# First expert layer: weight-buffer numbers of a pair of tiles in one loaded value, and fewer waits on TensorE and ScalarE

**Profiler page.** The page is one execution under the profiler, slowest core; times in us unless marked ns, Lnnn a source line. Parts: engine busy times, 40 slices in busy tenths (PEclk is TensorE's granted clock), DMA queues, the critical chain, the costliest instruction groups (busy, mean ns, idle before and its releaser), DMA issues. The chain is left out here.

```text
span 2808.4 us, 49196 instructions
## 1 busy us (share of the span) xinstructions
PE 2336.4 (83%) x11148; PEld 1750.8 (62%) x11149; DVE 1516.0 (54%) x2976; ACT 1186.8 (42%) x2092; POOL 1215.7 (43%) x1158
## 2 busy tenths in 40 slices
PE   5531888888888845999999999999999996599997
PEld 3320777777777733666666666666666664498997
DVE  5751444444444435666656666665666664444774
ACT  3320444444444423444444444444444443223553
POOL 1674333333333332444444444444444453065565
PEclk7655999999999976999999999999999998599999
DMA  3578777777777752000000000000000002336875
GB/s 131 219 285 301 157 164 164 171 160 168 156 168 164 146 150 91 16 1 16 15 16 15 16 15 16 15 15 1 15 16 15 15 1 92 115 65 164 242 236 138
DMA packets 132222, 285.38 MB, mean 102 GB/s; under 512 B 35216, under 2 KB 39696, under 8 KB 129936
## 3 DMA queue, kind: packets, MB, share of 16 engines
q0 software_dynamic: 43360, 101.25, 18.1%
q1 hardware_dynamic: 80112, 143.75, 15.8%
q10 hardware_dynamic: 8640, 39.33, 4.2%
HBM read 168.82 MB, written 115.43 MB: 101 GB/s over the span
## 5 line engine op out<-in xcount | busy, mean ns | idle before, releaser
L1508 POOL TENSOR_TENSOR X<-X,s_pT 128x512 f32<-128x512 f32 x256 | 322.3, 1290 | 518.8 <-ACT s_pT L1551 518.8
L766 POOL DMA_INDIRECT sum_a<-e_y,e_sidx x146 | 229.4, 1571 | 483.4 <-ACT e_y L813 309.4
L877 DVE TENSOR_TENSOR e_hT_lo<-e_ht,e_hT_hi 128x256 fp32r<-128x256 f32 x146 | 62.0, 425 | 338.4 <-ACT e_hT_hi L808 338.4
L1712 PE MATMUL s_b<-s_pT,kv 128*128 128x512 f32 x512 | 230.2, 592 | 0.0
L1613 DVE TENSOR_REDUCE s_top<-s_a 128x1 f32<-128x512 f32 x256 | 158.9, 682 | 102.8 <-PE s_a L1688 101.0
L813 ACT ACTIVATE e_y<-e_dn,e_meta 128x512 f32 (+1 forms) x146 | 100.6, 689 | 266.5 <-PE e_dn L942 266.5
L927 PE MATMUL e_gu<-e_gw,e_x_hi 128*128 (+1 forms) x584 | 211.3, 362 | 0.0
L928 PE MATMUL e_gu<-e_gw,e_x_hi 128*128 (+1 forms) x584 | 198.2, 339 | 0.0
L929 PE MATMUL e_gu<-e_gw,e_x_lo 128*128 (+1 forms) x584 | 198.0, 339 | 0.0
L1669 PE MATMUL s_a<-s_q,s_wqr 128*128 128x512 f32 x384 | 175.5, 592 | 3.2 <-DVE s_q L1590 1.8
L1504 POOL TENSOR_TENSOR s_s<-s_s,s_pT 128x512 f32<-128x512 f32 x128 | 163.3, 1276 | 22.3 <-POOL s_s L1500 10.0
(11 more groups left out here) (362 smaller groups left out, 6478.1 us busy)
## 6 DMA issues: line engine op xcount, KB each, us to landing
e_x<-slots SPq DMA_DIRECT2D x147, 256.0 KB, 2.6
f_raw_gu<-in_gu_b SPq DMA_DIRECT2D x17, 1408.0 KB, 6.3
e_raw_gu<-in_gu_a ACTq DMA_DIRECT2D x30, 768.0 KB, 5.1
e_raw_dn<-in_dn_a ACTq DMA_DIRECT2D x30, 512.0 KB, 3.7
f_raw_dn<-in_dn_b SPq DMA_DIRECT2D x17, 768.0 KB, 9.6
slots<-a_pad SPq DMA_DIRECT2D x33, 280.0 KB, 4.9
t_acc<-sum_a SPq DMA_DIRECT2D x8, 1024.0 KB, 6.5
s_raw<-in_heads SPq DMA_DIRECT2D x16, 512.0 KB, 3.3
```

Of the source, the lines that this page charges most:

```text
L766: pool.indirect_dma_start(out=accs[s], out_offset=bass.IndirectOffsetOnAxis(ap=sidx[:, s:s + 1], axis=0), in_=y[:, s, :], in_offset=None, ...
L1508: pool.tensor_tensor(rows, rows, y[:, j, :], ALU.add).then_inc(x_r, 1)
L1712: mm = pe.matmul(bp[:, 0, :], kv[:, SJ * b + j, :], pT[:, j, :], start=(j == 0), stop=(j == SJ - 1))
```

**Old kernel.**

- Time, median of 3 runs: 2811.76 us (2806.65 to 2812.66)
- The profiled execution's own time: 2810.5 us
- Its span in the trace: 2808.4 us
- Mean granted clock of TensorE: 0.929 of full speed
- PE busy over the span: 2336.4 us (83%)
- DVE busy: 1516.0 us (54%)
- ACT busy: 1186.8 us (42%)
- POOL busy: 1215.7 us (43%)
- PE busy from 400 to 600 us, inside the first experts: 168.06 of 200 us, granted clock 1.00
- DMA share from 400 to 600 us: 0.77

**Task.**

```python
def _L0_ffn_ref(hidden_states, gate_kernel, gate_proj, up_proj, down_proj):
    TOP_K = 8; NUM_EXPERTS = 32
    x2d = hidden_states.reshape(T, D)
    routing_weights = softmax(x2d @ gate_kernel)
    routing_weights, selected_experts = top_k(routing_weights, TOP_K)
    routing_weights = routing_weights / sum(routing_weights, axis=-1, keepdims=True)
    flat_experts = selected_experts.reshape(-1)
    sort_idx = argsort(flat_experts)
    sorted_inputs = take(x2d, sort_idx // TOP_K, axis=0)
    group_sizes = bincount(flat_experts, length=NUM_EXPERTS)
    w0 = ragged_dot(sorted_inputs, gate_proj, group_sizes)
    w1 = ragged_dot(sorted_inputs, up_proj, group_sizes)
    expert_out = ragged_dot(silu(w0) * w1, down_proj, group_sizes)
    per_token = take(expert_out, argsort(sort_idx), axis=0).reshape(T, TOP_K, D)
    return einsum('BKE,BK->BE', per_token, routing_weights)

x = x + tanh(g_ffn[0]) * _L0_ffn_ref(layernorm(x), ...)
```

**Change tried.** After the table of tiles is made, VectorE makes a second one, `parities`: for each pair p of tiles one number of four bits, the weight buffers of tiles 2p - 2, 2p - 1, 2p and 2p + 1. TensorE loads that one number at the head of each turn of its loop, in place of four experts, and takes the bits out of it with divisions and remainders. In `up` its waits for the low part of the rows and for the weights are left out, in `down` its waits for the down weights and for the result of the tile before; ScalarE's wait for the gate and up product of two tiles earlier is left out in `keep_x`.

```diff
--- before.py
+++ after.py
@@ -133,7 +133,7 @@
 
 
 def first_layer_attention(nc, cst, X, x_in, ctxT_in, wkT_in, bk_in, gamma_in, beta_in, gk_in, slots,
-                          accs, weights, bounds, tabs, K=K1, E=E1):
+                          accs, weights, bounds, tabs, parities, K=K1, E=E1):
 
     with ExitStack() as ctx:
         def mem(name, shape, dt=F32):
@@ -177,6 +177,8 @@
         odd_i, odd = mem("odd_i", [P, 1], I32), mem("odd", [P, 1])
         spare, real, plan, pads = mem("spare", [P, E]), mem("real", [P, E]), mem("plan", [P, 4]), mem("pads", [P, 2])
         past, pastn, beyond = (mem(n, [P, 2, E]) for n in ("past", "pastn", "beyond"))
+        odds, odd_f = mem("odds", [1, 2 * P], I32), mem("odd_f", [1, 2 * P])
+        pair_f, both = mem("pair_f", [1, P]), mem("both", [1, P])
         pad_f, pad_row = mem("pad_f", [P, E]), mem("pad_row", [1, E], I32)
 
         tr = [bank("tr0"), bank("tr1")]
@@ -656,6 +658,17 @@
                 dve.wait_ge(planp_r, 1)
                 step(dve.tensor_copy(tabs[:], planp[0:1, :]))
                 step.settle()
+                step(dve.tensor_scalar(odds[:], tabs[:, 0:2 * P], 1, None, ALU.bitwise_and))
+                step.settle()
+                step(dve.tensor_copy(odd_f[:], odds[:]))
+                step.settle()
+                by_pair = odd_f[:].rearrange("o (p s) -> o p s", s=2)
+                step(dve.scalar_tensor_tensor(pair_f[:], by_pair[:, :, 1], 2.0, by_pair[:, :, 0], ALU.mult, ALU.add))
+                step.settle()
+                step(dve.scalar_tensor_tensor(both[:, 1:P], pair_f[:, 1:P], 4.0, pair_f[:, 0:P - 1], ALU.mult, ALU.add))
+                step.settle()
+                step(dve.tensor_copy(parities[:, 1:P], both[:, 1:P]))
+                step.settle()
 
 
 class Weights:
@@ -682,7 +695,7 @@
                      self.dn_in[ds(e, 1)].rearrange("a p q d -> (a p) q d")).then_inc(self.dn_s[parity], 16)
 
 
-def first_experts(nc, cst, slots, accs, weights, bounds, tabs):
+def first_experts(nc, cst, slots, accs, weights, bounds, tabs, parities):
 
     with ExitStack() as ctx:
         def mem(nm, shape, dt=F32):
@@ -798,8 +811,6 @@
                 def keep_x(g):
 
                     until(act, xt_r, g + 1)
-                    if not isinstance(g, int) or g > 1:
-                        until(act, gu_r, g - 1)
                     act.activation(x_hi[:, ds(g % 2, 1), :, :].rearrange("p a c t -> p (a c t)"), xtp[:],
                                    ACT.Copy).then_inc(xhi_r, 1)
 
@@ -919,22 +930,17 @@
                     pe.transpose(htp[:, 0:P], h[:, 0:P], cst["ident"][:])
                     pe.transpose(htp[:, P:2 * P], h[:, P:2 * P], cst["ident"][:]).then_inc(ht_r, 1)
 
-                def up(g, s, e):
-                    until(pe, xlo_r, g + 1)
-                    until(pe, gulo_r, 2 * e + 2)
+                def up(s, parity):
                     for c in range(DC):
-                        w_hi, w_lo = (gw[:, ds(e % 2, 1), n, c, :].rearrange("p a w -> p (a w)") for n in (0, 1))
+                        w_hi, w_lo = (gw[:, ds(parity, 1), n, c, :].rearrange("p a w -> p (a w)") for n in (0, 1))
                         pe.matmul(gup[:, 0:W], x_hi[:, s, c, :], w_hi, start=(c == 0), stop=False)
                         pe.matmul(gup[:, 0:W], x_hi[:, s, c, :], w_lo, start=False, stop=False)
                         mm = pe.matmul(gup[:, 0:W], x_lo[:, s, c, :], w_hi, start=False, stop=(c == DC - 1))
                     mm.then_inc(gu_r, 1)
 
-                def down(g, e):
-                    until(pe, dnlo_r, e + 1)
-                    if not isinstance(g, int) or g > 0:
-                        until(pe, y_r, g)
+                def down(g, parity):
                     until(pe, hlo_r, g + 1)
-                    w1_hi, w1_lo, w2 = (dw[:, ds(e % 2, 1), n, :].rearrange("p a w -> p (a w)") for n in range(3))
+                    w1_hi, w1_lo, w2 = (dw[:, ds(parity, 1), n, :].rearrange("p a w -> p (a w)") for n in range(3))
                     pe.matmul(dnp[:], hT_hi[:, 0:P], w1_hi, start=True, stop=False)
                     pe.matmul(dnp[:], hT_lo[:, 0:P], w1_hi, start=False, stop=False)
                     pe.matmul(dnp[:], hT_hi[:, 0:P], w1_lo, start=False, stop=False)
@@ -943,28 +949,27 @@
 
                 pairs = pair_count(pe)
                 transposes(0, 0)
-                first = expert_of(pe, 1)
                 transposes(0, 1)
-                up(0, 0, 0)
+                up(0, 0)
+                parity = expert_of(pe, 1) % 2
                 transposes(1, 0)
                 hidden(0)
-                up(1, 1, first)
+                up(1, parity)
                 with pe.Fori(1, pairs) as p:
-                    before, now = expert_of(pe, 2 * p - 2), expert_of(pe, 2 * p)
-                    down(2 * p - 2, before)
+                    four = pe.value_load(parities[0:1, ds(p, 1)], min_val=0, max_val=15)
+                    down(2 * p - 2, four % 2)
                     transposes(p, 1)
                     hidden(2 * p - 1)
-                    up(2 * p, 0, now)
-                    before, now = expert_of(pe, 2 * p - 1), expert_of(pe, 2 * p + 1)
-                    down(2 * p - 1, before)
+                    up(0, four // 4 % 2)
+                    down(2 * p - 1, four // 2 % 2)
                     transposes(p + 1, 0)
                     hidden(2 * p)
-                    up(2 * p + 1, 1, now)
+                    up(1, four // 8)
                 last = last_tile(pe, 2)
-                down(last, expert_of(pe, last))
+                down(last, expert_of(pe, last) % 2)
                 last = last_tile(pe)
                 hidden(last)
-                down(last, E - 1)
+                down(last, (E - 1) % 2)
 
 
 def experts(nc, cst, name, xn_dram, accs, table, weights, chunks, pieces, bounds, cols, n_tiles, head, pairs, tail,
@@ -2040,10 +2045,11 @@
                 return first.enter_context(nc.sbuf_tensor(name, shape, dt))
 
             weights = Weights(mem1, sem, "e_", a["gu_a"], a["dn_a"])
-            bounds, tabs = mem1("bounds", [1, E1 + 4], I32), mem1("tabs", [1, 4 * P], I32)
+            bounds, tabs, parities = (mem1(n, [1, size], I32) for n, size in (("bounds", E1 + 4), ("tabs", 4 * P),
+                                                                              ("parities", P)))
             first_layer_attention(nc, cst, X, a["x"], a["ctxT"], a["wkT"], a["b_k"], a["gamma"], a["beta"],
-                                  a["gate_kernel"], slots, sum_a, weights, bounds, tabs)
-            first_experts(nc, cst, slots, sum_a, weights, bounds, tabs)
+                                  a["gate_kernel"], slots, sum_a, weights, bounds, tabs, parities)
+            first_experts(nc, cst, slots, sum_a, weights, bounds, tabs, parities)
         second_attention_all(nc, cst, X, sum_a, a["ctx"], a["cos_k"], a["sin_k"], a["heads"], a["heads_qr"],
                              a["heads_v"], a["cos_q"], a["sin_q"])
         table = mem("table_b", [P, COLS2 + NT + 2 * SUB, 2], I32)
```

**After the run.** The kernel now needs 3.2% less time.

The changed kernel took 2719.47 us (median of 4 runs, 2717.44 to 2724.55) against 2809.73 us before it (4 runs): a ratio of 0.9682 with a 95% interval of 0.9663 to 0.97, so about 90 us less. The prediction was 2771 us, with a range of 2742 to 2803: the way was right, the size was less than half of what came.

A forecast was written before the change was run, and what follows sets the result against it. TensorE was taken to bound the first experts' loop, idling on its instruction stream before down products; 0.43 us per tile over 94 tiles makes 40 us, so 2811.76 - 40 gives 2771 us, range 2742 to 2803 us.

The forecast's parts named there:

- What bounds the stretch: First experts: TensorE bounds the loop, idling before each down product on its own instruction stream; "issue" 94 times, 74.9 us.
- What a tile gains: TensorE's gaps before down products: 0.20 us left of 0.46, 0.40 of 1.00; 0.43 us per tile, 40 us over 94.
- The price of a gap: Before TensorE's down products: each gap counted by its idle time, 0.46 and 1.00 us in turn, with nothing on top.
- The tiles at the borders of the experts: 49 tiles where TensorE waits 42.7 us for VectorE's low part of the hidden rows: no gain counted.
- ScalarE's dropped wait and VectorE's new table: ScalarE's wait is off the path; VectorE's five short operations are hidden in its 51.04 us idle ahead of the experts.
- The way to slower: Bits' divisions and remainders redone per weight address: 0.1 us more in 146 tiles, about 2826 us; chance of slower 0.08.

**Why the prediction was right in direction and too small.**

The main cause of the measured 90 us is the time that TensorE spent on its own instruction stream, loads into registers and waits with their counting, ahead of the down products of the first experts. It shows as idle time whose releaser is "issue", and that fell from 74.9 us in 94 gaps to 5.6 us in 22. Both parts of the change on TensorE are needed for it: with the one loaded number alone, eight waits per turn kept, the kernel took 2750.4 us; with the waits left out alone, four loads per turn kept, 2750.2 us; with both 2719.5 us.

- **What bounds the stretch: right.** The prediction put TensorE's loop on the path and its "issue" gaps as what the change acts on. The stretch became 91.9 us shorter, the whole span 91.6 us: what was gained there arrived at the end. The records of TensorE's instruction stream show that the gap is this stream: ahead of the down product that began at 707.00 us in the kernel before, the loop's branch starts at 704.31 us, two loads at 704.80 and 705.56, three waits with their counting fill the time from 706.20, and the last instruction, for the weights' address, ends at 706.95.
- **What a tile gains: wrong, and this is the step that failed.** The prediction took gaps of 0.46 us in the middle of a turn and 1.00 us at its head, estimated that 0.20 and 0.40 us of them would be left, and so counted 0.43 us per tile for 94 tiles, 40 us. That was a guess of shares, with no price of a load or a wait behind it. The 95 such tiles of the loop gained 84.5 us from down product to down product, 0.89 us each: 0.64 us in the middle in place of 0.26, and 1.19 us at the head in place of 0.60. From the start of the last up matmul to that of the down product 0.19 us is left in the middle and 0.38 us at the head, where matmuls without a gap start 0.17 to 0.18 us apart. The head's gap was also larger than the one row taken for it, 1.18 us in the mean of these tiles.
- **The price of a gap: left out of the sum.** The prediction took a gap to cost its idle time. Matmuls that follow each other overlap by 0.17 us in the records, and a gap loses this too: of the 84.5 us only 70.2 us were idle time, the other 14.3 us came on top. The Trainium skill, Perfetto Trace Analysis, section Tensor Engine Instruction (MATMUL, LD_WEIGHTS), says that the profiler computes a matmul's end instead of observing it; the rows agree, as matmuls recorded as 0.34 us long start 0.17 us apart.
- **The tiles at the borders of the experts: nearly right.** The prediction counted nothing for the tiles whose gap ends with VectorE's low part of the hidden rows. The 48 of them in the loop gained 5.1 us in all, and 35 still wait for VectorE after the change.
- **ScalarE's dropped wait and VectorE's new table: right.** With ScalarE's wait put back the kernel took 2720.6 us, the same within the intervals. The five operations on VectorE are followed by 48.72 us in which it idles ahead of the experts.
- **The way to slower, arithmetic on the bits at each weight address: did not come.** The up product's matmuls still start 0.17 to 0.18 us apart, and the recorded instructions of all engines fell from 49196 to 47249; TensorE's are 1807 of these, 25 per turn of 72.

With 0.89 us per tile in place of 0.43 the prediction's sum gives 84.5 us, and with the 5.1 us at the borders 89.6 us. The two parts of the change don't simply add because of where their instructions stand. In the middle of a turn the stream comes early to the wait for VectorE's low part of the hidden rows: in the changed kernel it pauses there for 1.21 us in the median, so loads or waits ahead of it are free until they fill this pause. With four loads per turn and the waits left out, or with one load and the waits kept, no "issue" gap is left there; only with the four loads and the waits together, as before the change, does one show, and it makes 0.43 us per turn. At the head the branch and the load come first, 0.49 and 0.65 us of the stream, and no pause is left, so what is added there is paid. A second load of the packed number in the changed kernel shows it: at the head it made 24.9 us, 0.35 us per turn, in the middle nothing (2718.4 us), where 0.52 us of the pause remained. The number of loads in a place doesn't explain it: with two loads ahead of each down product and the waits left out, the same tiles show 0.22 us from the last up matmul to the down product in the middle and 0.97 us at the head.

In these traces loads and branches are recorded while matmuls still run: the load at the head began at 650.24 us, the last up matmul before it in order at 650.82 us. The Trainium skill, Perfetto Trace Analysis, section Sequencer Loop, says that engine instructions are pushed into a queue and wait there, while control instructions are executed by the sequencer's own microcode; the trace agrees with it. What the head would cost without the loop's branch is open: no run took the branch away.

**What to carry to other kernels.**

Idle time that ends with "issue" on the engine that bounds a loop was, in this kernel, time of its own instruction stream, and it fell from 74.9 to 5.6 us. Count the loads and the waits against register values per turn, look up what they take in the records of the stream, and take the price of a gap from start to start of the instructions around it, not from the idle time alone. Ask of each such instruction whether it stands where the stream has to pause anyway (here a load was free in the middle of the turn) or where it is late already (0.35 us at the head of the loop). Two changes that shorten one gap may each close it alone, so their gains don't add: measure them apart before writing down what each is worth.

**What the runs showed of the hardware.**

- One load into a TensorE register, with the two instructions recorded behind it, took 0.65 us of the instruction stream. A second one cost 0.35 us per turn at the head of the loop and nothing measurable in the middle, in the same kernel with the same value.
- With TensorE's loop faster, its neighbours waited more for transfers. These waits of the changed kernel, from 320 to 905 us, stand for more than before:

```profile
POOL e_sidx L775 <- DMA e_meta<-slots: 19.4, 28, 3.2
...
ACT e_y L824 <- POOLq L773: 15.0, 10, 3.0
```

Before, in the 670 us from 320 us on, GpSimd waited 0.4 us, once, for the transfers of the tiles' weights and row numbers, and ScalarE's result never for GpSimd's queue. The DMA share from 400 to 600 us rose from 0.77 to 0.86. TensorE itself waited for these transfers once, for 1.5 us. Whether they would hold a still faster loop is open; no run tried that.
